# Choosing the experts of 15 tiles ahead of the last gate, and one shared-expert tile ahead of the ranks

## The chip, the cores and the metric

The kernel runs on one core of a Trainium2 chip. The metric is the device time of one execution in microseconds (us); lower is better. A time given as the kernel's is the median of several runs. Spans and starts come from one profiled execution.

## What is computed

The input is 4 x 512 tokens of 256 features. A cross-attention block comes first, then a mixture of experts:

```
x = x + tanh(g_xattn) * xattn(layernorm(x), ctx)
flat  = layernorm(x)                              # 2048 tokens
probs = softmax(flat @ gate_W)                    # 8 experts
topk_w, topk_idx = top_k(probs, 2);  topk_w /= topk_w.sum()
out = 0.5 * gelu(flat @ shared_W + shared_b)
for e in range(8):
    out += combine[:, e] * (gelu(flat @ W1[e] + b1[e]) @ W2[e] + b2[e])
x = x + tanh(g_ffn) * (layernorm(out) * gamma + beta)
```

## The kernel before

The program is written out per engine, with semaphores set by hand; the order of an engine's instructions is the order of the text. Tokens lie in TILES = 16 tiles of 128 rows. Three phases follow each other.

The attention steps (`attention_steps`) carry one tile through attention, one through the second layer norm and one through the gate at a time. In the steps numbered 16 and 17 no scores are left: step 16 finishes attention of tile 15 and the gate of tile 14; step 17 turns the normalized rows of tile 15 (`row_transposes`, L1331) and computes its gate (L1357) into `G_ps`, 16 x 8 logits a token row, in PSUM bank 6. The transposes write another part of the same bank. Between the two gates TensorE does `shared(0)`, the first of 16 shared-expert tiles. `shared(t)` (L1276 for the bias, L1278 for the product) writes half a bank, ScalarE's Gelu of the tile (L766, two tiles at a time) empties it.

Routing follows. VectorE waits for all 16 gates and picks the two largest logits of each token with `largest` (L974 to L978), twice, over all 16 tiles at once: 128 x 128 elements, twelve steps, each waiting for the one before (`link`). The last step writes the mask `M_bf` (L985), and L987 sums it over the tiles (`Msum`). TensorE counts tokens per expert (`cnt_ps`, L1372) and ranks each token within its expert (`rank_ps`, L1368 and L1373). In its queue `shared(1)` to `shared(3)` stand ahead of the ranks. From counts and ranks VectorE computes positions (L992 to L1014) and builds one-hot blocks: `eq_hi` and `RH` (L1022, L1027), then four blocks of `OH_lo` (L1030, `oh_ready`). TensorE multiplies them, 8 pairs at a time (L1388), into `tab_ps`, the table of tokens by expert tile, with `shared(4)` to `shared(9)` ahead of the first block and `shared(10)` and `shared(11)` between blocks; `shared(12)` to `shared(15)` follow the table.

From the table VectorE takes row numbers, GpSimd gathers the rows of the first two expert tiles (L578), TensorE transposes them (L1401), ScalarE (`rows_high`, L760) and VectorE (`rows_low`, L1046) split them in two halves of 16 bits, and the 39 expert tiles run (`mixture_steps`, hidden matmuls on L1437). `rows_high(0)` stands behind all 16 Gelus on ScalarE. A gather needs the weights of the tile two before it to be copied out (L1059). SyncE stores the shared tiles, four at a time, once their Gelus are done (L425), and loads the second biases (L433) once both first gathers have landed.

The bf16 `ident`, `upper` and `ones_b` are constants; `RT[0]` is a free 128 x 128 piece of `BUF` at this point and later holds the combined weights.

Of the kernel before, what the change touches and what calls it, by code (L numbers as in the profile page):

```python
# [19 lines left out]
P = 128  # L20
# [4 lines left out]
EXPERTS, HID = 8, 1024  # L25
CHOICES = 2
TOKENS = B * S
TILES = TOKENS // P
# [29 lines left out]
ALU = mybir.AluOpType  # L58
ACT = mybir.ActivationFunctionType
AX = mybir.AxisListType.X  # L60


def build(nc, x, ctx_in, g_xattn, g_ffn, Wq, Wk, Wv, Wo, bo, W1, b1, W2, b2, gate_W, shared_W, shared_b,
          gamma, beta, out, xn2_dram, acc_dram):
    stack = ExitStack()
    with stack:
# [3 lines left out]
        def sem(name):  # L70
            return stack.enter_context(nc.semaphore(name))
# [157 lines left out]
        xsTh_ready, gelu_done, gh_ready = sem("xsTh_ready"), sem("gelu_done"), sem("gh_ready")  # L229
        xsTl_ready, gl_ready, yb_ready, y_ready, gi_ready = [  # L230
            sem(n) for n in "xsTl_ready gl_ready yb_ready y_ready gi_ready".split()]
        eq_ready, etile_ready, xTl_ready, sinv_ready, wchain, cw_ready, st_cw, w_taken = [
            sem(n) for n in "eq_ready etile_ready xTl_ready sinv_ready wchain cw_ready st_cw w_taken".split()]
        ld_f = [sem(f"ld_f{k}") for k in range(len(TAIL))]
# [7 lines left out]
        def wait(eng, s, value):  # L242

            if not isinstance(value, int) or value > 0:
                eng.wait_ge(s, value)
# [376 lines left out]
        def _(act):  # L622
# [133 lines left out]
            def rows_high(i):  # L756

                wait(act, xsT_mm, i + 1)
                wait(act, h_mm, 2 * i)
                act.activation(xsT16[:, 0].rearrange("p c n -> p (c n)"), PS[:, 5, 0:D], ACT.Copy  # L760
                               ).then_inc(xsTh_ready, 1)

            for t in range(TILES):
                if t % 2 == 0:
                    act.wait_ge(z_mm, t + 2)
                act.activation(XN2T[:, t, :], PS[:, t // 2 % 4, D * (t % 2):D * (t % 2 + 1)], ACT.Gelu  # L766
                               ).then_inc(z_gelu, 1)
                if t == 11:
                    act.wait_ge(b1_mm, 1)
                    act.activation(b1T[:, :], PS[:, 5, 0:EXPERTS * HC], ACT.Copy).then_inc(b1_ready, 1)  # L770
            rows_high(0)
            act.wait_ge(b1_ready, 1)
            act.wait_ge(etile_ready, 1)

# [37 lines left out]
        def _(dve):  # L812
# [152 lines left out]
            L = G_ps.rearrange("p (t e) -> p t e", e=EXPERTS)  # L965
            oh1, oh2, tmp, tmp2 = RT[1], RT[2], RT[3], RT[4]
            m1, m2, c1, c2, den, sinv = [sm[:, n, :] for n in range(6)]
            r8 = rank8[:, :].unsqueeze(1).to_broadcast(TE)

            def per_token(a):  # L970
                return a.unsqueeze(2).to_broadcast(TE)

            def largest(p, m, c, oh):
                link(dve.tensor_reduce(m, p, AX, ALU.max))  # L974
                link(dve.tensor_tensor(tmp, p, per_token(m), ALU.is_equal))
                link(dve.tensor_tensor(tmp, tmp, r8, ALU.mult))
                link(dve.tensor_reduce(c, tmp, AX, ALU.max))
                link(dve.tensor_tensor(oh, r8, per_token(c), ALU.is_equal))  # L978

            dve.wait_ge(g_mm, TILES)  # L980
            dve.wait_ge(c_pool, 12)
            largest(L, m1, c1, oh1)
            link(dve.scalar_tensor_tensor(tmp2, oh1, -1e30, L, ALU.mult, ALU.add))
            largest(tmp2, m2, c2, oh2)
            link(dve.tensor_tensor(M_bf[:, :, :], oh1, oh2, ALU.add), M_ready)  # L985
            with nc.allow_low_precision(reason="whole numbers up to TILES are exact"):
                dve.tensor_reduce(Msum[:, :], M_bf[:, :, :].rearrange("p t e -> p e t"), AX, ALU.add  # L987
                                  ).then_inc(Msum_ready, 1)
# [201 lines left out]
        def _(pe):  # L1190
# [93 lines left out]
            def step(g, u):  # L1284
                i = 2 * g + u
                v = 1 - u
                static = isinstance(i, int)

                def scores(h):
                    b = batch_of(g, u)  # L1290
                    if h == 0:
                        wait(pe, xT_ready, i + 1)
                    wait(pe, shifted, 2 * i - 2 + h + 1)
                    for c in range(DC):
                        for w in (HIGH, LOW):
                            a = at(A16[:, :, c, w, BANK * h:BANK * (h + 1)], b)
                            pe.matmul(S_ps[h], xnT16[u][:, HIGH, c, :], a, start=(c == 0 and w == HIGH), stop=False)  # L1297
                    wait(pe, xTl_ready, i + 1)
                    for c in range(DC):
                        a = at(A16[:, :, c, HIGH, BANK * h:BANK * (h + 1)], b)  # L1300
                        m = pe.matmul(S_ps[h], xnT16[u][:, LOW, c, :], a, start=False, stop=(c == DC - 1))
                    m.then_inc(s_mm, 1)

                if not static or i < TILES:
                    scores(0)
                if static and i == 1:
                    evacuated(pe, GROUPS - 1)
                if static and i == TILES + 1:
                    pe.wait_ge(c_pool, 6)
                    pe.wait_ge(c_coef, 5)  # L1310
                    pe.wait_ge(sb_ready, 1)
                    for s in range(2):
                        pe.wait_ge(st_x2T[s], 16 * (TILES // 2 - 2))
                    shared(0)
                if not static or 1 <= i <= TILES:
                    for h in range(2):
                        wait(pe, p_ready, 2 * i - 2 + h + 1)
                        wait(pe, pTl_ready, 2 * i - 4 + h + 1)
                        for j in range(4):
                            c0 = BANK * h + P * j  # L1320
                            m = pe.transpose(PT_ps[h][:, P * j:P * (j + 1)], E[:, v, c0:c0 + P], ident[:, :])
                        m.then_inc(pT_mm, 1)
                if not static or i < TILES:
                    scores(1)
                if not static or i + 1 < TILES:
                    transpose_x(i + 1, v)
                def row_transposes():
                    wait(pe, xn2_ready, i - 1)
                    wait(pe, x2T_ready, i - 2)
                    for c in range(DC):  # L1330
                        m = pe.transpose(x2T_ps[:, P * c:P * (c + 1)], xn2_b[u][:, P * c:P * (c + 1)], ident[:, :])  # L1331
                    m.then_inc(x2T_mm, 1)

                if not static or (i >= 2 and i != TILES):
                    row_transposes()
                if not static or 1 <= i <= TILES:
                    b = batch_of(g, u - 1)
                    wait(pe, x2_ready, i - 1)
                    for j in range(JC):
                        if j % 4 == 0:  # L1340
                            wait(pe, pT_ready, 2 * i - 2 + j // 4 + 1)
                            wait(pe, pTl_ready, 2 * i - 2 + j // 4 + 1)
                        high = at(VO16[:, :, j, HIGH, :], b)
                        pe.matmul(O_ps, PT16[:, v, HIGH, j, :], high, start=(j == 0), stop=False)  # L1344
                        pe.matmul(O_ps, PT16[:, v, LOW, j, :], high, start=False, stop=False)  # L1345
                        m = pe.matmul(O_ps, PT16[:, v, HIGH, j, :], at(VO16[:, :, j, LOW, :], b), start=False,  # L1346
                                      stop=(j == JC - 1))
                    m.then_inc(o_mm, 1)
                if static and i == TILES:
                    row_transposes()  # L1350
                if not static or i >= 2:
                    wait(pe, x2T_ready, i - 1)
                    k = i - 2
                    gate = (G_ps[:, EXPERTS * k:EXPERTS * (k + 1)] if static
                            else G_ps[:, bass.ds(k * EXPERTS, EXPERTS)])
                    for c in range(DC):
                        m = pe.matmul(gate, xn2T_b[u][:, c, :], gW[:, c, :], start=(c == 0), stop=(c == DC - 1))  # L1357
                    m.then_inc(g_mm, 1)

            attention_steps(pe, step)  # L1360

            for t in range(1, 4):
                shared(t)

            pe.wait_ge(M_ready, 1)
            Mf = M_bf[:, :, :].rearrange("p t e -> p (t e)")
            n = TILES * EXPERTS
            pe.matmul(rank_ps, upper[:, :], Mf, start=True, stop=False, skip_group_check=True)  # L1368
# [6 lines left out]
            m.then_inc(rank_mm, 1)  # L1375
            for s in range(2):
                pe.wait_ge(st_x2T[s], 16 * TILES // 2)
            for t in range(4, 10):
                shared(t)
            pe.wait_ge(ld_b1, 16)  # L1380
            pe.transpose(PS[:, 5, 0:EXPERTS * HC], b1_rows[:, :], ident[0:EXPERTS * HC, 0:EXPERTS * HC]
                         ).then_inc(b1_mm, 1)
            for k in range(PAIRS):
                if k % 8 == 0:
                    if 8 <= k <= 16:
                        shared(9 + k // 8)
                    pe.wait_ge(oh_ready, k // 8 + 1)
                m = pe.matmul(tab_ps, OH_lo[:, k, :], RH[:, k, :], start=(k == 0), stop=(k == PAIRS - 1))  # L1388
            m.then_inc(tab_mm, 1)
            for t in range(12, TILES):  # L1390
                shared(t)
            pe.wait_ge(b1_ready, 1)
            pe.wait_ge(etile_ready, 1)
# [8 lines left out]
                m.then_inc(xsT_mm, 1)  # L1402

            transpose_rows(0, 0)
            pe.wait_ge(z_gelu, TILES - 4)

            def expert(i):
# [75 lines left out]
```

## Time and profile before

| | us |
|---|---|
| median of 3 runs | 502.81 |
| lowest, highest | 501.89, 504.73 |
| profiled execution | 502.56 |
| its span | 500.8 |
| TensorE (PE) busy in the span | 436.4 |
| VectorE (DVE) busy | 352.3 |
| ScalarE (ACT) busy | 303.2 |
| GpSimd (POOL) busy | 257.0 |

The span is what the profile covers, from its first instruction to its last; the execution's own time also has what lies around it, 1.76 us here. Starts are us from the span's start. A row's "idle before" is the time in which the engine did nothing ahead of it, with the instruction that released it. PEclk is the clock granted to TensorE as a share of full speed.

### The profile page before, as it was taken

How to read it: one execution, taken by the hardware profiler on the slowest of the kernel's cores; microseconds unless marked ns; L12 is line 12 of the kernel's file. 1: busy time of each engine (PE TensorE's matmuls, PEld its weight loads, DVE VectorE, ACT ScalarE, POOL GpSimd, SP SyncE). 2: the span in 40 equal slices, each digit the busy share in tenths (PEclk: the TensorE clock that was granted, in tenths of full speed). 3: DMA queues.
4: the chain of work that ended last, by engine and by line, in shares of the span. 5: the costliest groups of instructions: out<-in, count | busy, mean ns of one | idle time of the engine just before them, and what ended most of it. 6: DMA issues, size and time to landing. Idle time of an engine off the chain costs nothing.

```text
span 500.8 us, 10906 instructions
## 1 busy us (share of the span) xinstructions
PE 436.4 (87%) x2656; PEld 283.3 (57%) x2657; DVE 352.3 (70%) x851; ACT 303.2 (61%) x692; POOL 257.0 (51%) x265
## 2 busy tenths in 40 slices
PE   4998679999999989888999999999999999999300
PEld 3776347767767756545555555555655566555200
DVE  0687869988999937758666666666666666666374
ACT  1599787777778744255566666555555555665232
POOL 6455688888889951413433344443334444342243
PEclk9999999999999987999999999999999999999955
DMA  6953225233223333376222222222222222232158
GB/s 247 374 180 128 85 84 169 85 105 127 88 101 128 126 115 80 111 234 163 34 44 43 43 37 40 41 43 43 43 43 42 36 38 43 43 43 34 21 172 163
DMA packets 38654, 47.78 MB, mean 95 GB/s; under 512 B 5410, under 2 KB 34148, under 8 KB 38500
## 3 DMA queue, kind: packets, MB, share of 16 engines
q1 hardware_dynamic: 28272, 34.41, 20.6%
q0 software_dynamic: 8864, 11.83, 14.9%
q10 hardware_dynamic: 1492, 1.22, 0.8%
q8 instruction: 12, 0.20, 0.2%
q14 instruction: 14, 0.11, 0.1%
HBM read 32.45 MB, written 12.91 MB: 91 GB/s over the span
## 4 chain that ended last, share of the span: by engine, by line
PE 57%; DVE 15%; ACT 8%; issue 7%; DMA 6%; POOL 5%; DVEq 1%; ACTq 0%; SPq 0%; POOLq 0%
PE PS L1437 19%; PE PS L1449 13%; PE PS L1453 7%; PE PS L1423 7%; PE PS L1278 4%; DVE mx L918 3%; DVE AT L931 2%; DVE rsum L942 2%; PE PS L1215 2%; POOL WE L308 2%; PE PS L1401 2%; ACT stage L301 2%; DMA BUF<-xn_rows,gslot 1%; ACT WE L667 1%; DMA stage<-L_ffn_W 1%
## 5 line engine op out<-in xcount | busy, mean ns | idle before, releaser
L783 ACT ACTIVATE AT<-PS,b1T 128x128 f32<-128x128 f32 x312 | 88.3, 365 | 90.6 <-PE PS L1423 90.6
L1437 PE MATMUL PS<-WE,R 128*128 x468 | 107.6, 380 | 6.1 <-issue 4.3
L603 POOL DMA_INDIRECT acc_rows<-AT,sslot x39 | 62.0, 1591 | 89.1 <-DVE AT L1117 89.1
L1449 PE MATMUL PS<-WE,AT 128*128 x312 | 103.7, 379 | 1.9 <-ACT AT L788 1.7
L1087 DVE SCALAR_TENSOR_TENSOR AT<-AT 128x512 f16<-128x512 f32 x78 | 54.0, 692 | 64.9 <-ACT AT L788 64.9
L1453 PE MATMUL PS<-WE,AT 128*128 x312 | 85.1, 273 | 0.4 <-DVE AT L1087 0.2
L578 POOL DMA_INDIRECT BUF<-xn_rows,gslot x39 | 39.5, 1012 | 85.3 <-DVE gslot L1041 85.0
L1437 PEld LDWEIGHTS PS<-WE,R 128*128 128x128 f16 x468 | 43.3, 98 | 57.8 <-issue 10.7
L308 POOL TENSOR_TENSOR WE<-stage,WE 128x1024 f16<-128x1024 f32 (+1 forms) x27 | 57.4, 2131 | 9.6 <-ACT stage L301 9.2
L1098 DVE COPY AT<-PS 128x512 f32<-128x512 f32 x78 | 50.0, 682 | 1.9 <-PE PS L1437 1.5
L788 ACT ACTIVATE AT<-AT 128x512 f16<-128x512 f32 x78 | 49.1, 630 | 2.5
L1449 PEld LDWEIGHTS PS<-WE,AT 128*128 128x128 f16 x312 | 30.5, 98 | 33.2 <-issue 2.5
L1423 PE MATMUL PS<-ident,AT 128*128 128x128 f32 x312 | 40.7, 273 | 1.3 <-DVE WE L1053 1.2
L1423 PEld LDWEIGHTS PS<-ident,AT 128*128 128x128 f32 x312 | 35.3, 141 | 6.3 <-issue 1.6
L525 POOL TENSOR_TENSOR AT<-AT,rinv 128x512 f32<-128x512 f32 x32 | 32.7, 1043 | 8.6 <-DVE rinv L946 8.0
L1344 PE MATMUL PS<-WE,AT 128*128 (+1 forms) x128 | 35.6, 278 | 1.3 <-DVE AT L931 1.3
L1346 PE MATMUL PS<-WE,AT 128*128 (+1 forms) x128 | 35.7, 279 | 0.0
L1345 PE MATMUL PS<-WE,AT 128*128 (+1 forms) x128 | 35.7, 279 | 0.0
L1297 PE MATMUL PS<-WE,BUF 128*128 128x512 f16 (+1 forms) x128 | 32.8, 379 | 3.0 <-DVE WE L851 2.1
L1453 PEld LDWEIGHTS PS<-WE,AT 128*128 128x128 f16 x312 | 30.5, 98 | 6.2 <-DVE AT L1087 1.4
L300 ACT ACTIVATE WE<-stage 128x1024 f16<-128x1024 f32 (+1 forms) x27 | 28.5, 1055 | 1.7 <-DMA stage<-L_ffn_W 1.7
L301 ACT ACTIVATE stage<-stage 128x1024 f32<-128x1024 f32 x27 | 28.4, 1052 | 0.0
(182 smaller groups left out, 763.2 us busy)
## 6 DMA issues: line engine op xcount, KB each, us to landing
stage<-L_ffn_W SPq DMA_DIRECT2D x31, 512.0 KB, 3.5
X<-x SPq DMA_DIRECT2D x4, 512.0 KB, 12.7
xn_rows<-BUF SPq DMA_DIRECT2D x16, 128.0 KB, 1.8
XR<-BUF SPq DMA_DIRECT2D x16, 128.0 KB, 2.0
acc_rows<-XR SPq DMA_DIRECT2D x4, 512.0 KB, 3.9
AT<-acc_rows SPq DMA_DIRECT2D x3, 512.0 KB, 5.5
out<-X SPq DMA_DIRECT2D x1, 1280.0 KB, 6.9
WE<-L_xattn_Wk SPq DMA_DIRECT2D x2, 512.0 KB, 6.8
```

Source lines behind the costliest of these rows:

```text
L301: act.activation(stage[:, s, :], stage[:, s, :], ACT.Copy, scale=W_SCALE).then_inc(scaled, 1)
L308: pool.tensor_tensor(at(W16[:, :, 1, :], k), stage[:, s, :], at(W16[:, :, 0, :], k), ALU.subtract).then_inc(pool_lo, 1)
L578: pool.indirect_dma_start(xs[:, u, :], None, xn2_dram, bass.IndirectOffsetOnAxis(ap=gcol[u], axis=0)).then_inc(ga[u], 16)
L603: pool.indirect_dma_start(acc_dram, bass.IndirectOffsetOnAxis(ap=scol[s], axis=0), ys[:, s, :], None, compute_op=ALU.add).then_inc(sc[s], 16)
L783: m = act.activation(g32[:, j, :], PS[:, 2 + h, P * (j % 4):P * (j % 4 + 1)], ACT.Gelu, bias=b1T[:, bass.ds(e * HC + j, 1)], scale=1 / W_S ...
L788: act.activation(g16[:, 0, 4 * h:4 * h + 4, :].rearrange("p j n -> p (j n)"), g32[:, 4 * h:4 * h + 4, :].rearrange("p j n -> p (j n)"), AC ...
L1087: dve.scalar_tensor_tensor(g16[:, 1, part, :].rearrange("p j n -> p (j n)"), g32[:, part, :].rearrange("p j n -> p (j n)"), H_SCALE, g16[: ...
L1098: dve.tensor_copy(h32[:, BANK * h:BANK * (h + 1)], PS[:, h, :]).then_inc(h_ready, 1)
L1423: m = pe.transpose(PS[:, 2 + h, P * j:P * (j + 1)], h32[:, c0:c0 + P], ident[:, :])
L1437: m = pe.matmul(PS[:, h, :], xsT16[:, a, c, :], wp, start=(n == 0 and a == HIGH), stop=(n == 3))
L1449: pe.matmul(PS[:, 4, :].rearrange("p (a n) -> p a n", a=2), g16[:, HIGH, j, :], w, start=(j == 0), stop=False, skip_group_check=True)
L1453: m = pe.matmul(PS[:, 4, 0:D], g16[:, LOW, j, :], w[:, 0, :], start=False, stop=(j == HC - 1), skip_group_check=True)
```

## The change

Two things are done, and a third follows from them.

First, VectorE no longer waits for all gates. When those of tiles 0 to 14 are there it copies their logits from PSUM to `RT[0]`, signals `lg_copied`, and runs the twelve steps on 128 x 120 elements. Then it waits for the last gate and runs the same twelve steps on the 128 x 8 of tile 15. `M_ready` therefore counts to 2. TensorE's transposes of tile 15 wait for `lg_copied`, because they write the PSUM bank that is read.

Second, one shared tile, not three, stands between the last gate and the ranks. All later ones move up by two places, so that tiles 11 to 14 follow the table, and tile 15 is put behind the transposes of the first expert tile.

Third, ScalarE runs `rows_high(0)` ahead of the Gelus of tiles 14 and 15.

```
-            dve.wait_ge(g_mm, TILES)
-            dve.wait_ge(c_pool, 12)
-            largest(L, m1, c1, oh1)
-            link(dve.scalar_tensor_tensor(tmp2, oh1, -1e30, L, ALU.mult, ALU.add))
-            largest(tmp2, m2, c2, oh2)
-            link(dve.tensor_tensor(M_bf[:, :, :], oh1, oh2, ALU.add), M_ready)
+            def choose(tiles, p):
...
+                largest(p, m1, c1, oh1)
+                link(dve.scalar_tensor_tensor(own2, oh1[:, tiles], -1e30, p, ALU.mult, ALU.add))
+                largest(own2, m2, c2, oh2)
+                dve.tensor_tensor(M_bf[:, tiles, :], oh1[:, tiles], oh2[:, tiles], ALU.add).then_inc(M_ready, 1)
...
+            early, last = slice(0, TILES - 1), slice(TILES - 1, TILES)
+            dve.wait_ge(g_mm, TILES - 1)
+            link(dve.tensor_copy(RT[0][:, early], L[:, early]), lg_copied)
+            choose(early, RT[0][:, early])
+            dve.wait_ge(g_mm, TILES)
+            choose(last, L[:, last])
+            dve.wait_ge(M_ready, 2)
...
                 def row_transposes():
+                    if static and i == TILES + 1:
+                        pe.wait_ge(lg_copied, 1)
...
-            for t in range(1, 4):
-                shared(t)
-            pe.wait_ge(M_ready, 1)
+            shared(1)
+            pe.wait_ge(M_ready, 2)
...
-            for t in range(4, 10):
+            for t in range(2, 8):
                 shared(t)
...
-                    if 8 <= k <= 16:
-                        shared(9 + k // 8)
+                    if k >= 8:
+                        shared(7 + k // 8)
...
-            for t in range(12, TILES):
+            for t in range(11, TILES - 1):
                 shared(t)
...
             transpose_rows(0, 0)
+            shared(TILES - 1)
...
             for t in range(TILES):
+                if t == TILES - 2:
+                    rows_high(0)
...
-            rows_high(0)
```

On VectorE, behind the statistics of tile 15, the row before began the choice of all 16 tiles; `AT` holds the maxima, `BUF` the one-hot arrays:

```order
L958 BN_AGGR mv2<-st2 128x2 [waits rstd2_ready,st2_ready]
L974 TENSOR_REDUCE AT<-PS 128x16 [waits c_pool,g_mm]
L975 TENSOR_TENSOR BUF<-PS,AT 128x128 [waits dchain]
L976 TENSOR_TENSOR BUF<-BUF,rank8 128x128 [waits dchain]
L977 TENSOR_REDUCE AT<-BUF 128x16 [waits dchain]
L978 TENSOR_TENSOR BUF<-rank8,AT 128x128 [waits dchain]
```

Now, at the same place and then at the end of the early choice:

```order
L960 BN_AGGR mv2<-st2 128x2 [waits rstd2_ready,st2_ready]
L997 COPY BUF<-PS 128x120 [waits g_mm,c_pool]
L983 TENSOR_REDUCE AT<-BUF 128x15 [waits lg_copied]
L984 TENSOR_TENSOR BUF<-BUF,AT 128x120 [waits dchain]
...
L992 TENSOR_TENSOR M_bf<-BUF 128x120 [waits dchain]
L983 TENSOR_REDUCE AT<-PS 128x1 [waits g_mm]
L984 TENSOR_TENSOR BUF<-PS,AT 128x8 [waits dchain]
L985 TENSOR_TENSOR BUF<-BUF,rank8 128x8 [waits dchain]
```

The twelve steps have become a copy, twelve of 120 elements, and twelve of 8.

On TensorE, between the last gate and the ranks, before (each `shared` is one row on L1276 and one on L1278):

```order
L1357 MATMUL PS<-gW,BUF 128x8
L1276 MATMUL PS<-R2,ones2 128x256
L1278 MATMUL PS<-R2,XR 128x256 x2
L1276 MATMUL PS<-R2,ones2 128x256 [waits shifted]
L1278 MATMUL PS<-R2,XR 128x256 x2
L1276 MATMUL PS<-R2,ones2 128x256
L1278 MATMUL PS<-R2,XR 128x256 x2
L1368 MATMUL PS<-M_bf,upper 128x128 [waits M_ready]
```

And now, from the transposes of the last row:

```order
L1350 MATMUL PS<-ident,BUF 128x128 [waits x2T_ready,xn2_ready,lg_copied]
L1350 MATMUL PS<-ident,BUF 128x128
L1376 MATMUL PS<-gW,BUF 128x8 [waits x2T_ready]
L1376 MATMUL PS<-gW,BUF 128x8
L1293 MATMUL PS<-R2,ones2 128x256
L1295 MATMUL PS<-R2,XR 128x256 x2
L1386 MATMUL PS<-M_bf,upper 128x128 [waits M_ready]
```

Two shared tiles have left this place, and the transposes have one more wait.

On TensorE ahead of the first expert tile, before:

```order
L1276 MATMUL PS<-R2,ones2 128x256
L1278 MATMUL PS<-R2,XR 128x256 x2
L1401 MATMUL PS<-ident,BUF 128x128 [waits pool_lo,ga0,etile_ready,b1_ready]
L1401 MATMUL PS<-ident,BUF 128x128
L1408 TENSOR_LOAD etile [waits z_gelu]
```

Now:

```order
L1419 MATMUL PS<-ident,BUF 128x128 [waits pool_lo,ga0,etile_ready,b1_ready]
L1419 MATMUL PS<-ident,BUF 128x128
L1293 MATMUL PS<-R2,ones2 128x256
L1295 MATMUL PS<-R2,XR 128x256 x2
L1427 TENSOR_LOAD etile [waits z_gelu]
```

The last shared tile has changed places with the transposes that wait for gather 0.

## Rows read from the trace of the kernel before

**Rows 1.** Stages: from:to, length, busy us (x instructions) per engine, PEclk, DMA share, GB/s

```profile
core 0: us, PE busy (x) PEld busy (x) DVE busy (x) ACT busy (x) POOL busy (x), PEclk, DMA share, GB/s
...
179.90:186.70 6.80, 5.24 (x30) 3.58 (x28) 2.24 (x7) 2.42 (x4) 3.41 (x6) 1.00 0.43 139
186.70:193.50 6.80, 6.80 (x30) 4.61 (x30) 4.27 (x20) 3.73 (x7) 0.00 (x0) 0.50 0.21 73
193.50:204.20 10.70, 10.70 (x72) 6.99 (x70) 9.96 (x19) 2.42 (x8) 1.73 (x5) 1.00 0.40 106
```

**Rows 2.** Chain that ended last: start us, us, what

```profile
184.80 0.61 PE PS L1357 x4
...
209.27 0.24 ACT XR L766
...
212.23 7.28 DMA BUF<-xn_rows,gslot
```

**Rows 3.** Timeline of VectorE: start us, us, engine, line, operation, out<-in [idle before]

```profile
181.71 0.18 DVE L958 BATCH_NORM_AGGREGATE mv<-st 128x2 f32<-128x6 f32 x1
185.45 0.29 DVE L974 TENSOR_REDUCE AT<-PS 128x16 f32<-128x128 f32 x1 [3.56 <-PE PS L1357]
...
189.01 0.29 DVE L985 TENSOR_TENSOR M_bf<-BUF 128x128 bf16<-128x128 f32 x1
189.33 0.38 DVE L987 TENSOR_REDUCE Msum<-M_bf 128x8 bf16<-128x128 bf16 x1
...
191.75 0.17 DVE L992 TENSOR_SCALAR BUF<-PS 128x8 int32<-128x8 f32 x1 [1.95 <-PE PS L1372]
...
192.36 0.57 DVE L996 TENSOR_TENSOR BUF<-BUF 128x8 f32<-128x8 f32 x3
...
199.10 4.63 DVE L1030 TENSOR_TENSOR AT<-BUF 128x1024 f16<-128x1024 f32 x4
```

**Rows 4.** Timeline of TensorE

```profile
181.38 0.61 PE L1357 MATMUL PS<-gW,BUF 128*128 128x8 f32 x4 [0.47 <-ACT BUF L732]
...
186.61 0.37 PE L1276 MATMUL PS<-R,ones 2*128 2x256 f16 x1
...
188.92 0.39 PE L1276 MATMUL PS<-R,ones 2*128 2x256 f16 x1
...
191.50 0.21 PE L1372 MATMUL PS<-Msum,ones_b 128*128 128x8 bf16 x1
191.57 0.70 PE L1373 MATMUL PS<-M_bf,ones_b 128*128 128x96 bf16 x12
...
195.32 0.28 PE L1276 MATMUL PS<-R,ones 2*128 2x256 f16 x1
...
196.59 0.28 PE L1276 MATMUL PS<-R,ones 2*128 2x256 f16 x1
...
203.55 0.60 PE L1388 MATMUL PS<-AT 128*128 128x39 f16 x16
...
210.92 2.76 PE L1437 MATMUL PS<-WE,R 128*128 x12 [1.46 <-DVE R L1046]
...
219.55 0.44 PE L1401 MATMUL PS<-ident,BUF 128*128 128x128 f32 x2 [1.01 <-DMA BUF<-xn_rows,gslot]
```

**Rows 5.** GpSimd's power step, one a tile: duration min/median/max

```profile
L534 POOL TENSOR_TENSOR rs<-ve,mhalf x16: 548/562/577, 71.4 to 182.3; 128x1 f32<-128x1 f32 x16
```

**Rows 6.** Timeline of ScalarE ahead of the first expert tile

```profile
209.82 0.39 ACT L760 ACTIVATE R<-PS 128x256 f16<-128x256 f32 x1
```

**Rows 7.** Stages with the third store's and gather 0's packets; gather 0's landing

```profile
205.25:207.00 1.75, 1.75 (x8) 1.02 (x8) 1.56 (x6) 0.27 (x1) 1.14 (x1) 1.00 0.88 300
...
207.50:208.25 0.75, 0.75 (x5) 0.30 (x4) 0.67 (x1) 0.00 (x0) 0.75 (x1) 1.00 0.64 175
...
L578 POOL DMA_INDIRECT BUF<-xn_rows,gslot x1: 1142/1142/1142, 205.8 to 205.8; - x1
...
DMA to landing us min/median/max: 3.0/3.0/3.0
```

More of the change, by code:

```diff
@@ L231, in build @@
             sem(n) for n in "xsTl_ready gl_ready yb_ready y_ready gi_ready".split()]
+        lg_copied = sem("lg_copied")
         eq_ready, etile_ready, xTl_ready, sinv_ready, wchain, cw_ready, st_cw, w_taken = [
@@ L967, in _, with per_token, largest @@
             m1, m2, c1, c2, den, sinv = [sm[:, n, :] for n in range(6)]
[L968 to L978, printed above, removed]
+            def choose(tiles, p):
+                n = tiles.stop - tiles.start
+                TE = [P, n, EXPERTS]
+                r8 = rank8[:, :].unsqueeze(1).to_broadcast(TE)
+                own, own2 = tmp[:, tiles], tmp2[:, tiles]
+                def per_token(a):
+                    return a[:, tiles].unsqueeze(2).to_broadcast(TE)
+                def largest(p, m, c, oh):
+                    link(dve.tensor_reduce(m[:, tiles], p, AX, ALU.max))
+                    link(dve.tensor_tensor(own, p, per_token(m), ALU.is_equal))
+                    link(dve.tensor_tensor(own, own, r8, ALU.mult))
+                    link(dve.tensor_reduce(c[:, tiles], own, AX, ALU.max))
+                    link(dve.tensor_tensor(oh[:, tiles], r8, per_token(c), ALU.is_equal))
+                largest(p, m1, c1, oh1)
+                link(dve.scalar_tensor_tensor(own2, oh1[:, tiles], -1e30, p, ALU.mult, ALU.add))
+                largest(own2, m2, c2, oh2)
+                dve.tensor_tensor(M_bf[:, tiles, :], oh1[:, tiles], oh2[:, tiles], ALU.add).then_inc(M_ready, 1)
@@ L980, in _ @@
+            dve.wait_ge(c_pool, 9)
+            early, last = slice(0, TILES - 1), slice(TILES - 1, TILES)
+            dve.wait_ge(g_mm, TILES - 1)
+            link(dve.tensor_copy(RT[0][:, early], L[:, early]), lg_copied)
+            choose(early, RT[0][:, early])
             dve.wait_ge(g_mm, TILES)
+            choose(last, L[:, last])
+            dve.wait_ge(M_ready, 2)
             dve.wait_ge(c_pool, 12)
-            largest(L, m1, c1, oh1)
-            link(dve.scalar_tensor_tensor(tmp2, oh1, -1e30, L, ALU.mult, ALU.add))
```

## The prediction

> **What bounds the kernel now.** I read the stages first, for the granted clock and for how full TensorE is [rows 1]. Between the last gate and the end of the routing table TensorE has no gap: it is busy for all of 186.7 to 193.5 us and 193.5 to 204.2 us, at a granted clock of 0.50 (its 1.2 GHz level) in the first and 1.00 (2.4 GHz) in the second. The half-speed stretch costs 3.4 us of its 6.8. The chain that ended last says the same [rows 2]: from the last gate (184.80 to 185.41) it stays on TensorE to 209.25 and leaves it only for the Gelus at 209.27. Then comes VectorE. It waits for the last gate, runs twelve linked steps of 128 elements from 185.45, has M_bf at 189.30 and Msum at 189.71, and then idles 1.95 us until TensorE has counted at 191.71 [rows 3, 4], because three shared tiles stand in front of the ranks. The later VectorE work, ending with the four one-hot blocks at 203.73, is nearly as late as TensorE: the last table matmul ends at 204.15 [rows 4]. I call that moment T. So two engines arrive within 0.4 us of each other, and a gain for one alone is not a gain.
>
> **Early choice.** VectorE is free at 181.89, the gate of tile 14 ends at 181.99 [rows 3, 4]. One copy of 128x120 is new; the nearest rows are 0.17 us for a tiny operation and 0.29 for 128x128 from PSUM, and I take 0.29. It then runs to 182.3. Twelve steps at the present spacing, (189.01 - 185.45)/11 = 0.32, take 3.9 and end at 186.2, so 0.8 us of them stick out behind the last gate at 185.41. The twelve steps for the last tile have 8 elements; three linked steps of that size take 0.57, that is 0.19 to 0.20 each with the gap [rows 3]. I take 0.20, 2.4 us in all, as the size fits; the other bound is 0.32, 3.9 us. M_bf is complete at 188.6 instead of 189.30: only 0.7 us earlier (bounds 188.5 and 190.1). The reason is fixed cost per step: one sixteenth of the elements still costs 0.20 of 0.32. The Trainium skill, page "VectorE: DVE Perf Modes", section "The TRN2 errata — SBUF-src ops pay a fixed extra latency per instruction", speaks against such a split: many small pieces each pay the latency again. The trace agrees with it; if cost went by elements alone, M_bf would be there at about 186.4.
>
> The copy also holds back TensorE's next transposes in the same PSUM bank (the new wait on lg_copied, with the last gate and everything behind it queued there). They start at 183.89, 1.6 us after the copy ends, so it costs nothing; if the copy came late, each 0.1 us would be 0.1 on the last gate. The early steps run beside GpSimd's three small operations that the last row needs. The power step among them took 548 to 577 ns over 16 tiles, most of them beside a busy VectorE [rows 5], so I charge 0 and at most 0.03.
>
> **One tile, not three, before the ranks.** Tile 1 ends at 186.6, TensorE waits until 188.65: a new gap of 2.0 us. Ranks took from 191.3 to 192.2, about 0.95 at half clock, and now wait some 0.05 for Msum (188.6 plus 0.4, less the first four matmuls). The count reaches VectorE at 189.2 instead of 191.75: 2.55 earlier. If VectorE set the end, the blocks would be done at 201.2 [rows 3].
>
> TensorE must be followed as well. Before T it now does one shared tile less (tiles 2 to 10 after the ranks, not 4 to 11, but two fewer ahead of them). A tile is 1.27 us at full clock (195.32 to 196.59) and 2.31 at half (186.61 to 188.92) [rows 4]. With the clock returning at 193.4 as now: ranks done 189.65; 3.75 us at half clock give 1.6 tiles; the other 4.4 of the six take 5.6, to 199.0; the bias transpose and first block 0.5; tiles 8, 9 and 10 with blocks between, 3 x 1.27 and 3 x 0.2, to 203.9. In one sum: 204.15 - 1.27 (a tile) + 2.0 (gap) + 0.05 - 1.0 (half of the gap fell in slow time that is lost anyway) = 203.9. **T moves by -0.25, not by -2.55**: VectorE's blocks at 201.2 wait for TensorE, the reverse of today. The former expected gain went into the gap.
>
> **After the table.** Four shared tiles stand between T and the transposes of the first expert tile before (12 to 15) and after (11 to 14): 5.1 us either way. The transposes then precede tile 15, and ScalarE takes the rows at once instead of behind two Gelus: rows at 209.82 [rows 6], some 0.3 earlier. But tile 15 (1.27) now stands in TensorE's queue between the transposes and the first hidden matmuls, which started at 210.92, T + 6.77 [rows 4]; transposes from T + 5.1, 0.25, tile 15, and it is T + 6.6. So -0.15; the bounds are 0 and -0.35. The weight copy that releases the third gather comes 0.3 earlier. That gather took 7.28 us beside other transfers and TensorE waited 1.01 for it at 219.55 [rows 2, 4]; it may pass on -0.35 or nothing. The last Gelus fall between and feed only a store that its queue reaches at 211.35; no charge.
>
> A transfer is moved too. The third store of shared tiles waits for the Gelu of tile 11, now behind T instead of ahead of it. Its packets ran 205.25 to 207.0, and gather 0's from 207.5 to 208.25, landing at 208.8 after 3.0 us [rows 7]. Now the store's start at T + 2.8 and run 1.75, to T + 4.55, across gather 0 at T + 3.35 to 4.1. Gather 0 has 0.4 us of slack before T + 5.1; between no delay and the full remaining 1.2 us the cost is 0 to 0.8. I take 0.1, since the slack covers about half of the 0.75 us in which the bursts overlap. It matters that tile 15 is now behind that wait and no longer covers it.
>
> **Sum:** -0.25 - 0.15 + 0.1 = **-0.3 us**. The profiled execution took 502.56 (span 500.8 and 1.76 around it), so 502.3; the median of the runs, 502.81, is 0.25 higher. I forecast 502.4.
>
> **Rivals.**
> (1) *The clock comes back later.* The new gap of 2.0 us lies just where the clock has fallen, and a fall is seen after such gaps now (TensorE busy 5.24 of 6.8 us ahead of it [rows 1]). If the low stretch grows by 3.4 us, the half-clock time again is 1.7 us of work: -0.3 + 1.7 = +1.4, 503.9. If it doubles (6.8 more), +3.1, 505.7. It turns slower than before from 0.6 us of extra low clock. Against it: from 188.65 on TensorE is as full as it is now. The Trainium skill, page "TensorE: Matmul & The Clock Gate", Part 1, says that idling leaves the clock at half and sustained work brings it back; by it this rival would hold, and no run here yet shows a gap at this place.
> (2) *The clock stays high.* With no half-speed stretch TensorE has ranks done at 189.4, six tiles by 197.0, waits for the first block at 197.7, and reaches T at 202.5: -1.65, in all -1.9, 500.7. VectorE's own path, -2.55 and -0.35, is the limit: 499.7. For it: the stretch after the gap is not bound to be slow. Against it: what precedes the fall is unchanged.
> (3) *Gather 0 stands in line behind the store:* 0.7 more than my sum, 503.0. The third gather, 7.28 us beside large transfers, speaks for it; the first two, which now fall between them and land in 3.0 and 3.7 us, say only what it costs without company.
> (4) *The change does not do what it says:* small steps cost as much as large ones, M_bf at 190.1. T is 1.5 less half of it, 0.75 later: 503.1.
>
> **Chances.** Forecast 0.46 (its own range 501.8 to 503.0), later clock 0.22, high clock 0.16, gather 0.10, small steps 0.06. The runs of before spread from 501.89 to 504.73 by themselves. The range 500.4 to 504.6 leaves out the doubled low stretch and the limit of the high clock. About 0.5%, 2.5 us, is what a measurement can tell here. Faster by more needs VectorE's limit: 0.10. Slower by more needs the doubled low stretch: 0.10. Within: 0.80.
>
> **What would show it.** M_bf complete near 188.6 and TensorE idle some 2 us before the ranks; count at VectorE near 189.2; the blocks done near 201.2 and VectorE, not TensorE, waiting 2 to 3 us for the table; T near 203.9; hidden matmuls at T + 6.6; gather 0 landing before T + 5.1. I am wrong if the low stretch has another length, which moves T by half of the difference, or if last-tile steps are not 0.2 us.

## The result, and the profile after

The changed kernel takes 507.11 us (median of 9 runs, 504.98 to 508.1). The kernel before, run beside it, takes 504.08 (9 runs, 501.89 to 505.93). The ratio is 1.0061, with a 95% interval of 1.004 to 1.0081: slower by about 3 us, where I had forecast 0.3 less. The profiled execution of before (502.56) was one of its shorter ones; that of after (508.1) is its longest. So the two traces differ by more, 5.6 us of span, than the medians do.

The stages of the changed kernel, with the columns of [rows 1]:

```profile
core 0: us, PE busy (x) PEld busy (x) DVE busy (x) ACT busy (x) POOL busy (x), PEclk, DMA share, GB/s
180.70:187.50 6.80, 5.19 (x29) 3.50 (x27) 5.38 (x12) 2.23 (x4) 3.41 (x6) 1.00 0.43 135
187.50:201.10 13.60, 10.05 (x38) 6.09 (x37) 12.32 (x42) 4.07 (x8) 1.72 (x5) 0.50 0.30 84
201.10:208.80 7.70, 7.70 (x60) 5.31 (x59) 2.56 (x3) 1.97 (x6) 0.00 (x0) 1.00 0.20 68
```

The clock falls at the same place as in [rows 1], a little over 1 us after the last gate, but stays at half (1.2 GHz) for 13.6 us instead of 6.8. TensorE has 10.05 us of work in it; the other 3.55 are the gap ahead of the ranks. That is the first thing to see. The second is on VectorE (timeline):

```profile
182.91 0.28 DVE L997 COPY BUF<-PS 128x120 f32<-128x120 f32 x1 [0.21 <-PE PS L1376]
...
184.18 0.28 DVE L986 TENSOR_REDUCE AT<-BUF 128x15 f32<-128x120 f32 x1
184.49 2.04 DVE L987 TENSOR_TENSOR BUF<-rank,AT 128x120 f32<-128x120 f32 x1
186.56 0.28 DVE L990 SCALAR_TENSOR_TENSOR BUF<-BUF 128x120 f32<-128x120 f32 x1
...
188.66 0.16 DVE L983 TENSOR_REDUCE AT<-PS 128x1 f32<-128x8 f32 x1
...
190.84 0.17 DVE L992 TENSOR_TENSOR M_bf<-BUF 128x8 bf16<-128x8 f32 x1
191.04 0.38 DVE L1004 TENSOR_REDUCE Msum<-M_bf 128x8 bf16<-128x128 bf16 x1
...
199.03 4.62 DVE L1047 TENSOR_TENSOR AT<-BUF 128x1024 f16<-128x1024 f32 x4
208.89 0.20 DVE L1052 COPY R<-PS 128x39 f32<-128x39 f32 x1 [5.23 <-PE PS L1406]
```

Eleven of the twelve early steps take 0.28 us, one takes 2.04. Beside it GpSimd has a large operation:

```profile
184.27 2.12 POOL L309 TENSOR_TENSOR WE<-stage,WE 128x1024 f16<-128x1024 f32 x1
```

It ends at 186.39, and the slow step at 186.53. In the kernel before, the same operation ran almost wholly ahead of the choice, which began at 185.45 [rows 3]:

```profile
183.46 2.12 POOL L308 TENSOR_TENSOR WE<-stage,WE 128x1024 f16<-128x1024 f32 x1
```

In the changed kernel M_bf is complete at 191.01. VectorE's last row above, the copy of the table, is the forecast reversal: VectorE has its blocks at 203.65 and waits 5.23 us for the table. TensorE, same kernel:

```profile
185.62 0.61 PE L1376 MATMUL PS<-gW,BUF 128*128 128x8 f32 x4 [0.47 <-ACT BUF L733]
...
191.06 0.29 PE L1386 MATMUL PS<-M_bf,upper 128*128 128x128 bf16 x1 [3.55 <-DVE M_bf L992]
...
194.48 0.39 PE L1293 MATMUL PS<-R,ones 2*128 2x256 f16 x1
...
196.81 0.39 PE L1293 MATMUL PS<-R,ones 2*128 2x256 f16 x1
...
214.83 0.41 PE L1419 MATMUL PS<-ident,BUF 128*128 128x128 f32 x2 [0.90 <-DMA BUF<-xn_rows,gslot]
...
216.37 2.76 PE L1456 MATMUL PS<-WE,R 128*128 x12
...
224.54 0.44 PE L1419 MATMUL PS<-ident,BUF 128*128 128x128 f32 x2
```

The gap ahead of the ranks is 3.55 us. Tiles behind it cost 2.33 (194.48 to 196.81), four of them at half clock. The chain of the same kernel shows the two gathers that it ran through:

```profile
210.46 4.23 DMA BUF<-xn_rows,gslot
...
217.68 6.82 DMA BUF<-xn_rows,gslot
```

Gather 0 takes 4.2 us instead of the 3.0 of [rows 7], and the transposes wait 0.90 for it.

Counted from the end of the last gate (185.41 before, 186.23 after, the end of the 0.61 on L1376), with T now the start of VectorE's copy of the table:

| us after the last gate | before | after |
|---|---|---|
| M_bf complete | 3.89 | 4.78 |
| first rank matmul | 5.70 | 4.83 |
| count at VectorE | 6.34 | 5.47 |
| four blocks done | 18.32 | 17.42 |
| table copy (T) | 18.78 | 22.66 |
| first transposes | 23.66, T + 4.9 | 28.60, T + 5.9 |
| first hidden matmuls | 25.51, T + 6.7 | 30.14, T + 7.5 |
| third gather's transposes | 34.14 | 38.31 |

VectorE's side gained 0.9 us. T lost 3.9, and the rows above account for all of it: one shared tile less ahead of T is -1.27, the gap is +3.55, and half clock is +1.6 (10.05 us of work ran at half speed instead of 6.80, and half of the difference is lost). So in these two traces the idle gap itself costs more than what it does to the clock. Of the 5.6 us between the spans 4.2 lie in this table; 0.8 are there before the gate, and 0.6 behind the last row, where the two programs are the same.

### The profile page after: what moved, and what is told of

The parts are those of the page before. It is cut to its first block, busy times and chain, and to the rows that moved or that the text cites. A ratio compares the mean times of both kernels' runs of the same rounds, so it can differ in the third digit from the quotient of the medians.

```text
span 506.4 us, 10920 instructions
## 1 busy us (share of the span) xinstructions
PE 438.2 (87%) x2656; PEld 283.8 (56%) x2657; DVE 356.0 (70%) x864; ACT 303.4 (60%) x692; POOL 257.1 (51%) x265
## 4 chain that ended last, share of the span: by engine, by line
PE 57%; DVE 17%; ACT 8%; DMA 6%; issue 6%; POOL 3%; DVEq 1%; ACTq 0%; SPq 0%; POOLq 0%
PE PS L1456 19%; PE PS L1468 13%; PE PS L1472 7%; PE PS L1442 6%; DVE mx L920 3%; PE PS L1295 3%; DVE AT L933 3%; DVE rsum L944 2%; DMA BUF<-xn_rows,gslot 2%; PE PS L1232 2%; PE PS L1419 2%; ACT stage L302 2%; DMA stage<-L_ffn_W 1%; ACT WE L668 1%; ACT WE L301 1%
```

## The experiments

Theory G: a VectorE operation with two inputs in SBUF stands still while a large GpSimd operation that reads SBUF runs, and the early choice now falls on one. Theory K: the gap ahead of the ranks holds TensorE's clock at half. Theory S: gather 0 is late because the third store now runs beside it. The rival to K was H: the split choice itself costs the 3 us. K says what the gap does to the clock; the idle time of the gap is a cost of its own beside it.

Since the length of the low stretch differs from run to run, one number is taken from every timed run: its total time at half clock, 2 x (1 - mean granted clock) x span. About 28 us of it lies at the end of the kernel in both traces above, where TensorE has no work left and loses nothing by it. The number also counts idle time at half clock, such as the gap.

| kernel | median us (runs) | before beside it | ratio, 95% interval | median time at half clock, us |
|---|---|---|---|---|
| changed | 507.11 (9) | 504.08 | 1.004 to 1.0081 | 45.6 |
| choice alone | 504.12 (12) | 504.38 | 0.9979 to 1.0011 | 38.7 |
| order alone | 507.13 (6) | 504.38 | 1.0049 to 1.0093 | 46.0 |
| changed, GpSimd earlier | 505.77 (12) | 504.38 | 1.0007 to 1.0053 | 42.3 |
| changed, tail undone | 508.74 (6) | 504.38 | 1.0058 to 1.0109 | 47.6 |
| GpSimd earlier, two tiles | 503.93 (12) | 504.24 | 0.9978 to 1.0019 | 40.1 |
| changed, gap filled | 505.77 (12) | 504.24 | 1.002 to 1.0063 | 38.8 |
| before, filled | 502.27 (12) | 504.24 | 0.9942 to 0.9987 | 34.0 |
| changed, store later | 506.88 (12) | 504.24 | 1.0023 to 1.0077 | 46.0 |
| changed, filled | 508.10 (7) | 504.12 | 1.0043 to 1.009 | 43.5 |
| all together | 502.68 (12) | 504.12 | 0.9948 to 0.9991 | 35.0 |

The kernel before has 39.2 to 40.2 in these comparisons. The change adds about 6 us. Half of that, 3 us, is the most that the clock can have taken, and it took less, since a part of the added time is the gap, in which there was no work to lose: in the traces 6.8 us were added and 1.6 us of work lost. That the change also costs 3.0 us is thus no proof that the clock costs all of it.

Each interval compares a kernel with the kernel before. By the spread of their runs, two variants of the changed kernel can be told apart only when their medians differ by more than 1 to 2 us.

**The choice alone.** The order of the shared tiles as before, the choice split (ScalarE's rows too stand behind all Gelus again; not shown).

```
-            shared(1)
+            for t in range(1, 4):
+                shared(t)
...
-            for t in range(2, 8):
+            for t in range(4, 10):
...
-            for t in range(11, TILES - 1):
+            for t in range(12, TILES):
...
-            shared(TILES - 1)
```

> VectorE's split choice alone; the shared tiles stand as before (three ahead of the ranks, ScalarE's rows behind all Gelus). Theory G (a VectorE operation with two SBUF inputs stands while GpSimd's 128x1024 low part runs): L987 takes about 2 us instead of 0.28 once, M_bf is complete 4.8 us after the last gate (3.9 before), yet TensorE is still on its third shared tile, so no gap, a low-clock stretch of 6.8 us as before, and a time of -0.3 to +0.3 us against before. Rival H (the split choice itself costs the 3 us): +2 to +3 us.

Measured: no difference (0.9995). One step again took 2.04 us (timeline of VectorE of this kernel):

```profile
183.73 2.04 DVE L986 TENSOR_TENSOR BUF<-rank,AT 128x120 f32<-128x120 f32 x1
```

M_bf came 4.4 us after the gate, less than the 4.8 expected, because the gate itself ran at half clock in this trace (1.02 instead of 0.61). H is out: the choice alone costs nothing that twelve runs show. The profiled run also missed the 6.8 us expected: its low stretch was 10.2 us.

**The order alone.** The reverse: choice of 16 tiles at once, order as changed (with ScalarE's rows ahead of the last two Gelus).

```
-            for t in range(1, 4):
-                shared(t)
+            shared(1)
...
-            for t in range(4, 10):
+            for t in range(2, 8):
...
-            for t in range(12, TILES):
+            for t in range(11, TILES - 1):
...
+            shared(TILES - 1)
```

> The order of the shared tiles alone (one ahead of the ranks, the last behind the first transposes, rows ahead of the last two Gelus), with the choice of all 16 tiles at once as before. Theory K (the gap ahead of the ranks keeps TensorE's clock at half): M_bf comes 3.9 us after the last gate, the gap is 2.6 us, the low-clock stretch is longer than the 6.8 us of before, in most runs 10 to 13.7, and the time is +1 to +3 us. Rival H (the split choice costs it): within 0.5 us of before.

Measured: 507.13, the whole loss, 2.75 us against the kernel before. The profiled execution happened to be the shortest of the six, with a gap of 1.63 us instead of the expected 2.6, since the last gate and tile 1 ran at half clock:

```profile
183.50:193.70 10.20, 8.42 (x35) 5.73 (x36) 7.85 (x32) 4.37 (x7) 2.65 (x6) 0.50 0.28 96
```

It has 39.2 us at half clock in all and took 504.25; the other five have 42.4 to 48.7 and took 506.2 to 508.6.

**GpSimd's large operation earlier.** GpSimd waits for VectorE ahead of its three small operations for tile 15; the large one now stands in that wait.

```
+                if static and i == TILES:
+                    for q in step_quarters(i, g, u):
+                        pool_low(pool, q, u if not static or i >= SPLIT_LEAD else q % 2)
                 if not static or 1 <= i <= TILES:
...
-                if not static or i <= TILES:
+                if not static or i < TILES:
```

> The changed kernel with GpSimd's last low part of the attention steps moved ahead of its three small operations for tile 15, into the time in which it waits for VectorE. Theory G: L987 takes 0.28 us, M_bf is complete 3.1 us after the last gate, the gap ahead of the ranks is 1.9 us instead of 3.55. If only the length of the gap mattered the time falls by 0.9 to 1.7 us against the changed kernel; if the low-clock stretch also shortens to 6.8 us, by 3 to 4. Rival (VectorE stood for another reason): L987 still 2 us, no change.

Timelines of GpSimd and VectorE:

```profile
179.42 2.14 POOL L309 TENSOR_TENSOR WE<-stage,WE 128x1024 f16<-128x1024 f32 x1
```

```profile
184.00 0.29 DVE L990 TENSOR_TENSOR BUF<-rank,AT 128x120 f32<-128x120 f32 x1
...
188.59 0.17 DVE L995 TENSOR_TENSOR M_bf<-BUF 128x8 bf16<-128x8 f32 x1
```

No step stands still, M_bf is complete 3.0 us after the gate: theory G. The median is 1.3 us below the changed kernel's, in the lower of the two bands expected and little more than these runs can tell; the gap was 1.7 us and the low stretch 10.2. Against the kernel before, 1.4 us are still lost, with a gap of 1.7 us.

**The tail undone.**

```
-            for t in range(11, TILES - 1):
+            for t in range(11, TILES):
...
-            shared(TILES - 1)
...
-                if t == TILES - 2:
-                    rows_high(0)
...
+            rows_high(0)
```

> The changed kernel with tile 15 back ahead of the transposes of the first expert tile, and ScalarE's rows back behind all Gelus. Theory S (gather 0 lands late beside the third store and now nothing covers it): TensorE waits 0 to 0.2 us for the gather instead of 0.9, hidden matmuls start 6.8 to 7.9 us after the table; against the changed kernel 0 to 0.4 us slower, since five tiles stand after the table and 1.27 is paid for 0.9 of waiting. Rival (the late gather cost the full 0.9): 0.5 to 0.9 us faster.

Measured: 508.74, a median 1.6 above the changed kernel's, where 0 to 0.4 was expected; with six runs the difference is not clear of noise, and the time at half clock was 2 us more as well. The wait for gather 0 is gone, but the hidden matmuls start at T + 8.0 instead of T + 7.5. By the third gather's transposes this is made up (38.1 us after the gate, 38.3 in the changed kernel). So undoing the tail wins nothing, and which of the two orders is better is not shown.

**Two tiles ahead of the ranks,** on the kernel with GpSimd earlier.

```
             shared(1)
+            shared(2)
...
-            for t in range(2, 8):
+            for t in range(3, 9):
...
-                    if k >= 8:
-                        shared(7 + k // 8)
+                    if 8 <= k <= 16:
+                        shared(8 + k // 8)
```

> The run with GpSimd's low part moved earlier, and two shared tiles (1 and 2) ahead of the ranks instead of one. M_bf is complete 3.0 us after the last gate, before tile 2 ends, so there is no gap on TensorE. Theory K (it is the gap that keeps the clock at half): the low stretch is 6.8 to 10.2 us as in the runs without a gap; ranks 3.6 us after the gate, table at 17.5 to 19.2, the hidden matmuls 7.4 after it; 0.3 to 1.5 us faster than before. Rival (the low stretch is long whatever the gap, because the ranks come early): 10.2 to 13.7 low, 1 to 2 us slower than before.

TensorE's timeline between gate and ranks has no idle time left:

```profile
186.14 0.39 PE L1296 MATMUL PS<-R,ones 2*128 2x256 f16 x1
186.46 2.08 PE L1298 MATMUL PS<-R,XR 128*128 128x256 f32 x4
188.46 0.39 PE L1296 MATMUL PS<-R,ones 2*128 2x256 f16 x1
188.78 2.07 PE L1298 MATMUL PS<-R,XR 128*128 128x256 f32 x4
190.65 0.31 PE L1390 MATMUL PS<-M_bf,upper 128*128 128x128 bf16 x1
```

Stage of the trace:

```profile
185.00:191.80 6.80, 6.62 (x32) 4.75 (x32) 3.43 (x19) 4.00 (x7) 0.00 (x0) 0.50 0.34 116
```

The low stretch was 6.8 us, the ranks began 4.45 us after the gate (3.6 expected; both tiles ran at half clock), T came 17.5 after it, and the time is that of before (0.9999): 3.2 us better than the changed kernel. The expected 0.3 to 1.5 us better than before were not seen. The order of the tail is still the changed one here, and gather 0 is still waited for (0.78 us), so neither is what costs the 3 us. The ranks may come early; what must not come with them is the gap.

**The gap filled.**

```
             shared(1)
+            for _ in range(40):
+                pe.matmul(PS[:, 5, 0:P], ones_b[:, :], upper[:, :], start=True, stop=True)
             pe.wait_ge(M_ready, 2)
```

> The changed kernel with 40 matmuls of no use (128x128 of constants into a free bank) behind tile 1, in the gap ahead of the ranks. They take 2.2 us at full clock and 4.3 at half, so at half they push the ranks back by some 0.8 us. Theory K: the low stretch is 6.8 to 10.2 us instead of 13.65, and the kernel 1 to 3 us faster than the changed one (504 to 506 beside 507.1). Rival (the fall itself sets the length): still 13.65, and 0 to 0.8 us slower.

Stage of the trace:

```profile
187.90:191.30 3.40, 3.40 (x35) 3.40 (x34) 2.88 (x17) 1.19 (x2) 0.00 (x0) 0.50 0.48 154
191.30:205.50 14.20, 13.73 (x105) 9.42 (x102) 12.03 (x29) 4.84 (x13) 1.73 (x5) 1.00 0.30 80
```

The same choice, the same slow step, M_bf at the same 4.77, and the low stretch is 3.4 us instead of 13.6. Over 12 runs the time at half clock fell from 45.6 to 38.8: theory K. The median time is 1.3 us lower, at the low end of the 1 to 3 expected; the spread of the runs leaves open whether the kernel is faster at all. With the time at half clock back at the level of before, the kernel is still 1.5 us slower than before. The gap is still there, as useless work: T lies where before's does (18.9 us after the gate), although one shared tile less stands ahead of it, and the hidden matmuls come 0.5 us later than before's, behind the late gather.

**The idle pieces ahead of the last gate filled,** in the kernel before.

```
                 def row_transposes():
+                    if static and i == TILES + 1:
+                        for _ in range(8):
+                            pe.matmul(PS[:, 5, 0:P], ones_b[:, :], upper[:, :], start=True, stop=True)
...
+                    if static and i == TILES + 1:
+                        for _ in range(6):
+                            pe.matmul(PS[:, 5, 0:P], ones_b[:, :], upper[:, :], start=True, stop=True)
                     wait(pe, x2T_ready, i - 1)
```

> The kernel before with 8 matmuls of no use between the first shared tile and the last row's transposes, and 6 between those and the last gate, where TensorE idles 0.62 and 0.47 us. If these idle pieces make the clock fall, it stays at full through the routing: tiles at 1.27, M_bf still at 3.9 after the gate, table 2 to 3 us earlier, 1 to 2.5 us faster than before. If the fall has another cause, 0 to +0.3.

```profile
179.90:186.70 6.80, 6.01 (x45) 4.39 (x42) 2.34 (x8) 2.88 (x5) 4.18 (x8) 1.00 0.44 138
186.70:202.20 15.50, 14.76 (x101) 9.63 (x100) 14.11 (x36) 6.17 (x17) 1.73 (x5) 1.00 0.39 107
```

The first row is the stage ahead of the fall in [rows 1], with 6.01 us busy instead of 5.24; now there is no fall. T comes 17.0 us after the gate, 1.8 earlier than before (2 to 3 expected). 502.27 us: 2.0 faster than before (0.9965), and 4.8 faster than the changed kernel by the medians.

**The same filling in the changed kernel,** with its gap open.

> The changed kernel with the 8 and 6 matmuls of no use ahead of the last gate (as in the filled kernel of before), and its gap of 3.55 us ahead of the ranks left open. If the low clock is a matter of idle pieces anywhere near, the open gap alone still brings a fall: low stretch 3.4 to 10 us behind the gate, 504.5 to 506.5, slower than the filled kernel of before by 2 to 4 us. If only the idle pieces ahead of the gate set the fall: clock full, 503.5 or less.

```profile
189.58 0.29 PE L1392 MATMUL PS<-M_bf,upper 128*128 128x128 bf16 x1 [3.57 <-DVE M_bf L992]
```

```profile
187.40:197.60 10.20, 8.02 (x32) 4.82 (x32) 9.07 (x36) 3.87 (x7) 1.73 (x5) 0.50 0.20 45
```

Full clock up to and through tile 1, which ends at 186.01. Then the gap of 3.57, and 1.4 us into it the clock falls, for 10.2 us. So the gap makes a fall by itself. The 508.1 measured is above the 504.5 to 506.5 that I expected, and 5.8 above the filled kernel of before, not 2 to 4; only the fall, and roughly its length, were foreseen. With the gap open the fillings ahead of the gate show no gain.

**The third store behind the gathers,** in the changed kernel.

```
-            for k in range(B - 1):
+            for k in range(B - 2):
                 store_shared(k)
             for s in range(2):
                 sp.wait_ge(ga[s], 16)
+            store_shared(B - 2)
```

> The changed kernel with the third store of shared tiles behind the first two gathers in SyncE's queue. Theory S (that store delays gather 0): gather 0 lands in 3.0 us, the transposes start at the table copy + 4.9 instead of + 5.9, the hidden matmuls at + 6.5 instead of + 7.5; the third gather now has one more store ahead of the biases, so the net gain against the changed kernel is 0 to 1 us. Rival (GpSimd's own queue delays it): the transposes stay at + 5.9.

```profile
211.93 0.38 PE L1420 MATMUL PS<-ident,BUF 128*128 128x128 f32 x2
...
213.47 2.76 PE L1457 MATMUL PS<-WE,R 128*128 x12
```

The transposes start without idle time at T + 4.9, the hidden matmuls at T + 6.4 instead of T + 7.5: theory S. The third gather's transposes then wait 1.29 us for their rows, where the changed kernel's did not wait, and come only 0.8 us earlier against T. The median (506.88 beside 507.11) shows no gain that can be told from noise; both kernels have about 46 us at half clock.

**All together:** GpSimd earlier, two tiles, both fillings, the store later.

> What the runs point to, together: choice of 15 tiles early, GpSimd's low part earlier, two shared tiles ahead of the ranks, the idle pieces ahead of the last gate filled, the third store behind the first gathers. Expected: L987 0.28 us, no low clock in the routing in the profile, ranks at gate + 3.1, blocks done at + 15.7, table copy near + 16.1 (17.0 in the filled kernel of before), transposes 4.9 and hidden matmuls 6.4 behind it: 1 to 1.5 us faster than the filled kernel of before, 3 us faster than before. Rival: VectorE's shorter path is worth nothing, as filled before.

Measured: 502.68, 1.4 faster than before (0.997) instead of 3. In its trace T comes 15.5 after the gate, the hidden matmuls 21.9 (before 25.5; filled before 23.7), all at full clock. At the third gather TensorE waits 1.31 us:

```profile
215.78 0.44 PE L1430 MATMUL PS<-ident,BUF 128*128 128x128 f32 x2 [1.31 <-DMA BUF<-xn_rows,gslot]
```

The filled kernel of before waits there too (0.86 us), and at this point the one with everything together is still 1.9 us ahead of it, 30.4 us after the gate beside 32.4; their profiled executions differ by the same 1.9 us, 500.62 and 502.55. Yet by the medians, 502.68 and 502.27, there is no gain, and the two intervals overlap nearly whole. Whether VectorE's shorter path is worth anything on top of the fillings thus stays open.

**The conflict by itself:** the kernel before, with GpSimd's large operation held until the last gate.

```
+                if static and i == TILES:
+                    pool.wait_ge(g_mm, TILES)
                 if not static or i <= TILES:
```

> The kernel before with GpSimd's last 128x1024 low part (2.1 us) held until the last gate, so that it runs beside the choice of all 16 tiles. Theory G (two SBUF inputs on VectorE stand beside GpSimd's operation): the first such step of the choice, the product with rank8 or the compare from SBUF, takes 1.5 to 2.1 us instead of 0.29, the reductions and the steps that read PSUM stay at 0.29, M_bf is 1.3 to 1.8 us later. Rival (the stop in the changed kernel had to do with the copy or the PSUM bank): all steps at 0.29.

Timelines of GpSimd and VectorE:

```profile
186.61 2.13 POOL L308 TENSOR_TENSOR WE<-stage,WE 128x1024 f16<-128x1024 f32 x1 [2.01 <-PE PS L1359]
```

```profile
186.56 0.29 DVE L976 TENSOR_REDUCE AT<-PS 128x16 f32<-128x128 f32 x1 [3.56 <-PE PS L1359]
186.89 0.29 DVE L977 TENSOR_TENSOR BUF<-PS,AT 128x128 f32<-128x128 f32 x1
187.21 1.68 DVE L978 TENSOR_TENSOR BUF<-BUF,rank 128x128 f32<-128x128 f32 x1
188.93 0.29 DVE L979 TENSOR_REDUCE AT<-BUF 128x16 f32<-128x128 f32 x1
```

L977 has one input in PSUM and runs at 0.29 in the middle of GpSimd's operation. L978 has both in SBUF and ends 0.15 after it. Neither the copy nor the PSUM bank of the changed kernel is needed for the stop: theory G. M_bf is 1.4 later and T (18.79 after the gate) is where it was, since three tiles still cover it. This kernel ran once (504.61 us), so it shows the stop and not what it costs in all.

## Why the prediction was wrong

**The step that failed** is TensorE's way to the table, computed "With the clock returning at 193.4 as now". Two of its terms were wrong. The larger is the -1.0 for the clock ("half of the gap fell in slow time that is lost anyway"): the gap lengthens the slow time in which it falls. In the trace the low stretch went from 6.8 to 13.6 us and the work done in it from 6.80 to 10.05 us, which is +1.6 instead of -1.0. The other is the gap, +2.0: it was 3.55, by the slow step beside GpSimd. Together they make up the 4.1 us between the -0.25 forecast for T and the +3.9 measured. Without a gap (choice alone, two tiles) the loss is absent, with the order alone it is whole, and with the gap filled the time at half clock is back at 38.8, from 45.6. The traces thus give shares, 2.3 us for the gap less the tile and 1.6 for the clock; the medians do not separate them.

My rival (1) had this mechanism, and its upper end, the doubled low stretch, is what the trace shows. Its +3.1 beside the +3.0 measured is in part luck: it counted a gap of 2.0 and no slow step, and the trace that doubled is 5.6 us longer, not 3. I gave it 0.22, and its upper end less, because "TensorE is as full as it is now" from the ranks on. TensorE was that full, 10.0 us without a pause from 191.06 on, and the clock stayed at half all the same. The range's upper end, 504.6, left this out.

The other steps:

- *The clock's general rule.* The Trainium skill, page "TensorE: Matmul & The Clock Gate", Part 1, says that idling leaves the clock at half and that sustained work brings it back, and by it rival (1) was to hold. The traces agree with its direction: with the idle pieces ahead of the last gate filled there was no fall, and the filled changed kernel shows the fall inside its gap. How soon work brings the clock back is for the measurement to say: 6.8 us of work without a pause in the kernel before, 10.0 us in the changed one.
- *M_bf at 188.6, 3.2 after the gate:* wrong, 4.8. The sizes were right (0.28 for 120 elements, 0.20 from step to step for 8), and with GpSimd's operation moved M_bf came at 3.0. What failed is "I charge 0 and at most 0.03" for what runs beside GpSimd. I looked at GpSimd's three small operations and at whether VectorE slows them, and not at the large one behind them, whose place in [rows 1]'s first stage is visible as POOL busy time, nor at whether it slows VectorE. It was 1.76 us on the slow step (2.04 less 0.28), and made the gap 3.55 instead of 2.0; with that operation moved the gap was 1.7. The Trainium skill, page "SBUF — State Buffer", section "Who interferes with whom", states it: a VectorE instruction with two SBUF inputs contends with a GpSimd instruction that reads SBUF, and the later one waits for the whole of the other. Row L978 of the last experiment agrees with it to 0.15 us. In the kernel before the choice began at 185.45 [rows 3], just as the large operation ended (185.58).
- *The copy costs the last gate nothing:* right as far as it shows. It ended at 183.19, the transposes that wait for it started at 184.74.
- *VectorE's blocks earlier by 2.55, then idle:* the idle time was right (5.23 us), the gain 0.9 (17.42 after the gate beside 18.32), mostly by the slow step; with GpSimd's operation moved it was 2.45 (15.87).
- *T moves by -0.25:* it moved by +3.9 in the trace.
- *Gather 0, 0.1 us:* mis-sized. The mechanism was right and the price was that of rival (3): 4.2 us instead of 3.0 and a wait of 0.90. The delay was 1.2, so the cost came out at the upper bound of 0.8 that I had named, and not at 0.1.
- *Hidden matmuls 0.15 earlier against T:* with the gather on time (store later) they came at T + 6.4 instead of T + 6.7, so 0.3 earlier; with it late, 0.75 later. The third gather took 6.8 instead of 7.3 us, and its transposes, which no longer had to wait, came only 0.3 later against T.
- *Rival (4):* wrong; steps of 8 elements do cost 0.20.
- *The median.* I set the forecast against 502.56 and 502.81. The kernel before takes 504.1 to 504.4 in larger samples, so 1.3 to 1.6 us of the 4.7 between 502.4 and 507.11 are in the base, not in the change.

What stays open: why the low stretch is 3.4, 6.8, 10.2 or 13.6 us in the traces, and why the time at half clock differs by up to 10 us between runs of one kernel (39.2 to 48.7 with the order alone); how the 3 us divide between gap and clock over many runs; and how much of the late gather's 1.0 us reaches the end, since putting it right moved no median.

## What to carry to other kernels

Work that TensorE does while another engine computes is not only filler. Before taking independent matmuls out of such a place, price the wait that is left at its full length and add a longer stretch at half clock behind it, here 3.55 us and 1.6 us; and leave as much work there as the other engine needs, here two tiles and not one. Where short idle pieces stood ahead of the routing, useless matmuls were worth more than idle time: fourteen of them gave 2.0 us in the kernel before, more than any reordering. In the changed kernel with its gap open the same fourteen gave no gain. And when a chain is moved to an earlier place on VectorE, look at everything that GpSimd runs there, for both engines, and at which steps read both inputs from SBUF.

## What the runs showed of the hardware

- TensorE's granted clock fell 1.4 us into a gap of 3.57 us that followed a well-filled stretch, and came back only 10.2 us after the fall, though the engine had been busy without a pause from the end of the gap (8.0 us). In the changed kernel it stayed at half through 10.0 us of work without a pause. In the gap-filled kernel, with 40 small bf16 matmuls in the gap, the low stretch was 3.4 us. One trace each.
- A VectorE step with two SBUF inputs took 2.04 and 1.68 us instead of 0.28 beside a GpSimd operation of 2.1 us, and ended 0.14 and 0.15 after it. A reduction from PSUM and a step with one input in PSUM took 0.29 beside such an operation; a reduction from SBUF took 0.28 across the start of one.
- A gather of 128 rows took 4.2 us beside one store of 512 KB, 3.0 in the same kernel with the store moved away, and 3.0 in the kernel before, where the store's packets had gone ahead of it.
